# Column sums in three rounds: the sum over channel chunks moved from TensorE to the vector engine and POOL

## The chip, the cores and the metric

One core of a Trainium2 chip. The metric is the device time of one execution in microseconds, as the median of several runs.

## The reference, cut to what matters

A graph layer comes first (weighted neighbour means, two products, a norm). Then the feed-forward layer repeats one step 30 times on 3125 rows of 256 channels:

```python
def step(h, _):
    h = h + 0.01 * jnp.tanh(h)
    h = h * jax.nn.sigmoid(h)
    h = _layernorm(h, ln_w, ln_b)
    h = jnp.einsum('bsc,dc->bsd', h, W) + b
    return (h, None)
x, _ = jax.lax.scan(step, x, None, length=N_ITERS)
```

## The kernel before

The feed-forward rows lie transposed, channels on partitions, in 7 groups of 448 rows and two channel chunks of 128; 30 steps on 7 groups make 210 blocks, and 14 slots are unrolled in the loop body. In slot q TensorE makes the products of block q (line 913), the column sums of block q-2 (line 945: SiLU and squares, two chunks each, so four rounds of matmuls against a column of ones) and spreads the factors of block q-3 (line 785). ScalarE makes tanh of block q (line 471), SiLU and squares of block q-1 (lines 481, 489) and the squared means of block q-2 (line 494). The vector engine transposes the sums of block q-2 (line 749), adds tanh to block q (line 734) and normalizes block q-3 (lines 753 and 756: the full value and its fp16 high part). POOL makes the reciprocal roots of block q-2 (lines 387 to 392) and the fp16 low part of block q-4 (line 397). Each engine runs its own stream in this order, and semaphores counted by block hold the streams together.

Of the kernel before, what the change touches and what calls it, by code (L numbers as in the profile page):

```python
# [31 lines left out]
ALU = mybir.AluOpType  # L32
# [4 lines left out]
def gnn_ffn_kernel(nc, x, src, dst, edge_weight, w_self, w_neigh, gnn_bias, ln_w, ln_b, w_ffn, b_ffn, out):  # L37
# [35 lines left out]
    with ExitStack() as ctx:  # L73
# [57 lines left out]
        b100 = sb("b100", [128, KC])  # L131
        zero_col = sb("zero_col", [128, 1])
        stats = sb("stats", [128, 2, 128])
        mean2 = sb("mean2", [128, 2, GT])
        vstep = sb("vstep", [128, 2, GT])
        rstep = sb("rstep", [128, 2, GT])
# [18 lines left out]
        psZ = ps[:, 0:4, :]  # L155
        psF = ps[:, 4:6, :]
        psS = ps[:, 6, 0:128]


        s_dst = sem("dst_loaded")  # L160
# [53 lines left out]
        s_silu = [sem(f"silu_chunk_{c}_ready") for c in range(KC)]  # L214
        s_sq = sem("squares_ready")
        s_sum2 = sem("column_sums_ready")
        s_sums0 = sem("column_sums_cleared")
        s_eps = sem("epsilon_made")
        s_ve = sem("variances_with_epsilon")
# [53 lines left out]
        def wait_block(eng, s, q, d):  # L273

            if not isinstance(q, int) or q - d >= 0:
                eng.wait_ge(s, q - d + 1 if isinstance(q, int) else q + (1 - d))

        def stats_of(r, row):

# [53 lines left out]
        @block.gpsimd  # L333
        def _(pool):
            nc.gpsimd.memset(ident[:], 0.0).then_inc(s_pool, 1)
            pool.wait_ge(s_pool, 1)
            nc.gpsimd.affine_select(out=ident[:], in_=ident[:], compare_op=ALU.not_equal, fill=1.0, base=0,
                                    pattern=[[-1, 128]], channel_multiplier=1).then_inc(s_ident, 1)
            nc.gpsimd.memset(neighT[:, :, C:C + 1], 1.0 / (SHIFT * C)).then_inc(s_cst, 1)
            nc.gpsimd.iota(iota_f[:], pattern=[[1, SPAN]], base=0, channel_multiplier=0,  # L340
                           allow_small_or_imprecise_dtypes=True).then_inc(s_cst, 1)
            nc.gpsimd.memset(mhalf[:], -0.5).then_inc(s_cst, 1)
            nc.gpsimd.memset(eps4[:], LN_EPS).then_inc(s_eps, 1)

            pool.wait_ge(s_cst, 3)
            for g in range(NG):
                rows = rows_of(g)
                pool.wait_ge(s_var, g + 1)
                nc.gpsimd.tensor_tensor(rstd[:, rows], var[:, rows], mhalf[0:P, :], ALU.pow).then_inc(s_rec0, 1)
                pool.wait_ge(s_rec0, 2 * g + 1)  # L350
                nc.gpsimd.tensor_tensor(sd[:, rows], mv[:, rows, 0], rstd[:, rows], ALU.mult).then_inc(s_rec0, 1)
                pool.wait_ge(s_rec0, 2 * g + 2)
                nc.gpsimd.tensor_scalar(shift[:, rows], sd[:, rows], -1.0, SHIFT, ALU.mult, ALU.add).then_inc(s_rec, 1)

            pool.wait_ge(s_ln1w, 16 * NG)
            with pool.Fori(0, BODIES) as i:
                for seg in range(SEGS):

                    pool.wait_ge(s_idx, i * SEGS + (seg + 1))
                    pool.sem_inc(s_go, 1)  # L360
                    for r in range(seg * SEG, (seg + 1) * SEG):
                        nc.gpsimd.indirect_dma_start(  # L362
                            out=gath[:, r, :], out_offset=None, in_=ln1_dram[:, :],
                            in_offset=bass.IndirectOffsetOnAxis(ap=idx[:, r:r + 1], axis=0)).then_inc(s_g[r], 16)


            def layer_step(g):
                if g < NG:
                    pool.wait_ge(s_ss, (g + 1) * GT)
                    nc.gpsimd.tensor_scalar(ssq[:, rows_of(g)], ssq[:, rows_of(g)], EPS_NORM ** 2, None, ALU.max).then_inc(s_pool, 1)  # L370
                    pool.wait_ge(s_pool, g + 2)
                    nc.gpsimd.tensor_tensor(norm[:, rows_of(g)], ssq[:, rows_of(g)], mhalf[0:P, :], ALU.pow).then_inc(s_norm, 1)
                if 1 <= g <= NG:
                    n = g - 1
                    pool.wait_ge(s_var, NG + n + 1)
                    nc.gpsimd.tensor_tensor(rstd[:, rows_of(n)], var[:, rows_of(n)], mhalf[0:P, :], ALU.pow).then_inc(s_rstd1, 1)


            def bias_residual(g):
                pool.wait_ge(s_first, g + 1)  # L380
                nc.gpsimd.tensor_tensor(x_sb[:, rows_of(g), :], x_sb[:, rows_of(g), :],  # L381
                                        bff_bc[:, :].unsqueeze(1).broadcast_to([P, GT, C]), ALU.add).then_inc(s_xb, 1)

            def rstd_of(q, b, r):
                wait_block(pool, s_sumT, q, b)
                wait_block(pool, s_m2, q, b)
                nc.gpsimd.tensor_tensor(vstep[:, r, :], stats_of(r, 16), mean2[:, r, :], ALU.subtract).then_inc(s_v, 1)
                wait_block(pool, s_v, q, b)
                nc.gpsimd.tensor_tensor(vstep[:, r, :], vstep[:, r, :], eps4[:, :], ALU.add).then_inc(s_ve, 1)  # L389
                wait_block(pool, s_ve, q, b)  # L390
                wait_block(pool, s_fac, q, b + 2)
                nc.gpsimd.tensor_tensor(rstep[:, r, :], vstep[:, r, :], mhalf[:, :], ALU.pow).then_inc(s_rs, 1)  # L392

            def low_part(q, b, g):
                wait_block(pool, s_hn, q, b)
                wait_block(pool, s_hi, q, b)
                nc.gpsimd.tensor_tensor(loT[:, g, :, :], hnT[:, g, :, :], hiT[:, g, :, :], ALU.subtract).then_inc(s_lo, 1)  # L397

            def slot(q, i):
                if isinstance(q, int) and q in BIAS_AT:  # L400
                    bias_residual(BIAS_AT.index(q))
                if lagged(q, 2):
                    rstd_of(q, 2, (i - 2) % 2)
                if lagged(q, 4):
                    low_part(q, 4, (i - 4) % NG)

            pool.wait_ge(s_cst, 3)
            ffn_slots(slot, pool, layer_step)

        @block.scalar  # L410
        def _(act):
# [73 lines left out]
            def square_rows(q, i):  # L485
                for c in range(KC):
                    wait_block(act, s_silu[c], q, 1)
                wait_block(act, s_sum2, q, 3)
                nc.scalar.activation(sqT[:, (i - 1) % 2, :, :], sT[:, (i - 1) % NG, :, :], ACT.Square).then_inc(s_sq, 1)  # L489

            def square_means(q, b, r):
                wait_block(act, s_sumT, q, b)
# [18 lines left out]
        def _(dve):  # L511
# [239 lines left out]
            def normalize(q, b, r, g):  # L751
                wait_block(dve, s_fac, q, b)
                nc.vector.tensor_tensor(strips(hnT[:, g, :, :]), strips(sT[:, g, :, :]), factors(r), ALU.mult).then_inc(s_hn, 1)  # L753

            def high_part(q, b, r, g):
                nc.vector.tensor_tensor(strips(hiT[:, g, :, :]), strips(sT[:, g, :, :]), factors(r), ALU.mult).then_inc(s_hi, 1)  # L756

# [8 lines left out]
            def slot(q, i):  # L766
                if isinstance(q, int) and q == 0:
                    nc.vector.memset(psS, 0.0).then_inc(s_sums0, 1)
                if lagged(q, 2):
                    sums_to_columns(q, 2, (i - 2) % 2)  # L770
                if lagged(q, 0):
                    sum_u(q, i)
                else:
                    result(q - K_LAST, 0)
                    result(q - K_LAST, 1)
                if lagged(q, 3):
                    normalize(q, 3, (i - 3) % 2, (i - 3) % NG)
                    high_part(q, 3, (i - 3) % 2, (i - 3) % NG)

            ffn_slots(slot, dve, layer_step)  # L780
# [2 lines left out]
        def _(pe):  # L783
# [147 lines left out]
                                              start=(m == 0), stop=(m == len(TERMS) - 1))  # L931
                mm.then_inc(s_zr, 1)

            def column_sums(q, b, r, g):

                if isinstance(q, int) and q == b:
                    pe.wait_ge(s_sums0, 1)
                wait_block(pe, s_sq, q, b)
                wait_block(pe, s_sumT, q, b + 1)
                parts = [(src, row, c) for src, row in ((sT[:, g, :, :], 0), (sqT[:, r, :, :], 1)) for c in range(KC)]  # L940
                for n, (src, row, c) in enumerate(parts):
                    nodes = src[:, c, :].rearrange("p (b j i) -> p j b i", j=GT, i=PJ)
                    for j in range(GT):
                        o = psS[32 * j:32 * j + 32, :].rearrange("p (b y) -> p b y", y=32)[:, :, 0:PJ]
                        mm = nc.tensor.matmul(o, ones_c[:, row, :], nodes[:, j, :, :],  # L945
                                              start=(n == 0), stop=(n == len(parts) - 1), tile_position=(0, 32 * j))
                mm.then_inc(s_sum2, 1)
# [17 lines left out]
            def slot(q, i):  # L965
                main(q, i, 0)
                main(q, i, 1)
                if lagged(q, 2):
                    column_sums(q, 2, (i - 2) % 2, (i - 2) % NG)
                if lagged(q, 3):  # L970
                    spread_factors(q, 3, (i - 3) % 2)

# [25 lines left out]
```

## Time and profile before

| what | value |
|---|---|
| time, median of 3 runs | 1392.59 us (1391.55 to 1393.03) |
| profiled execution: its own time, its span | 1393.2 us, 1391.0 us |
| busy share of the span: PE, DVE, ACT, POOL | 88%, 69%, 55%, 80% |
| chain that ended last: PE products L913, POOL gathers L362, PE column sums L945 | 32%, 19%, 13% |
| column sums L945, matmuls on SiLU (numT) | x3360, 125.2 us busy |
| tanh and SiLU of one chunk, ACT L471 and L481 (128x448) | 626 ns, 657 ns |
| squares of both chunks, ACT L489 (128x896) | 950 ns |

The shares are of the whole span. The graph layer takes roughly the first 40% of it, the feed-forward steps the rest. In the tables "gath" also names the buffers that reuse its space (tanh sums, squares, low parts), "numT" the SiLU rows, "iota_f" the fp16 high parts and "work" the normalized rows.

### The profile page before, as it was taken

How to read it: one execution, taken by the hardware profiler on the slowest of the kernel's cores; microseconds unless marked ns; L12 is line 12 of the kernel's file. 1: busy time of each engine (PE TensorE's matmuls, PEld its weight loads, DVE VectorE, ACT ScalarE, POOL GpSimd, SP SyncE). 2: the span in 40 equal slices, each digit the busy share in tenths (PEclk: the TensorE clock that was granted, in tenths of full speed). 3: DMA queues.
4: the chain of work that ended last, by engine and by line, in shares of the span. 5: the costliest groups of instructions: out<-in, count | busy, mean ns of one | idle time of the engine just before them, and what ended most of it. 6: DMA issues, size and time to landing. Idle time of an engine off the chain costs nothing.

```text
span 1391.0 us, 35022 instructions
## 1 busy us (share of the span) xinstructions
PE 1228.1 (88%) x12112; PEld 896.4 (64%) x12113; DVE 960.5 (69%) x1832; ACT 759.6 (55%) x1428; POOL 1106.6 (80%) x1291
## 2 busy tenths in 40 slices
PE   0778888887887787599999999999999999999997
PEld 0777777776776776456666666666666666666657
DVE  8443433333333346788888888888888888888886
ACT  4100000000000003788888888888888888888882
POOL 4777777777777772598888888888888888888896
PEclk9955555555555559799999999999999999999999
DMA  8333333333333330000000000000000000000003
GB/s 239 107 106 105 105 107 107 105 105 107 106 105 105 107 106 9 1 2 2 0 0 0 0 0 0 0 0 0 0 0 0 0 0 0 0 0 0 0 1 93
DMA packets 24244, 63.65 MB, mean 46 GB/s; under 512 B 7561, under 2 KB 9268, under 8 KB 24150
## 3 DMA queue, kind: packets, MB, share of 16 engines
q0 software_dynamic: 18816, 51.41, 12.9%
q1 hardware_dynamic: 4894, 10.72, 2.6%
q10 hardware_dynamic: 442, 0.65, 0.2%
q14 instruction: 77, 0.63, 0.1%
q8 instruction: 15, 0.25, 0.1%
HBM read 56.33 MB, written 6.41 MB: 45 GB/s over the span
## 4 chain that ended last, share of the span: by engine, by line
PE 62%; POOL 21%; issue 9%; DVE 5%; DMA 2%; DVEq 1%; ACT 0%; POOLq 0%; ACTq 0%
PE ps L913 32%; POOL gath L362 19%; PE ps L945 13%; PE ps L785 9%; PE ps L840 5%; PE ps L929 1%; PE ps L854 1%; DMA gath<-ln_scratch,idx 1%; DMA x_sb<-in_x_dram 1%; DVE x_sb L701 1%; POOL x_sb L381 1%; DVE y_sb L694 1%; POOL rstep L392 1%; PE ps L888 1%; DVE st L705 1%
## 5 line engine op out<-in xcount | busy, mean ns | idle before, releaser
L362 POOL DMA_INDIRECT gath<-ln_scratch,idx x392 | 372.0, 949 | 126.2 <-issue 120.1
L840 PE MATMUL ps<-onehot,gath 128*128 128x64 f32 x1568 | 338.1, 402 | 93.5 <-DVE onehot L634 68.7
L840 PEld LDWEIGHTS ps<-onehot,gath 128*128 128x128 f32 x1568 | 329.9, 314 | 111.7 <-DVE onehot L634 81.7
L397 POOL TENSOR_TENSOR gath<-work,iota_f 128x896 f16<-128x896 f32 x210 | 398.9, 1900 | 0.6 <-DVE iota_f L756 0.6
L913 PE MATMUL ps<-iota_f,w 128*128 128x448 f16 x1624 | 373.5, 352 | 0.0
L471 ACT ACTIVATE gath<-ps,bcol 128x448 f32<-128x448 f32 x406 | 254.1, 626 | 95.3 <-PE ps L913 95.3
L446 ACT COPY lnT<-ps 128x224 f32<-128x224 f32 x28 | 9.7, 346 | 456.0 <-PE ps L785 456.0
L481 ACT ACTIVATE numT<-gath,bcol 128x448 f32<-128x448 f32 x406 | 246.6, 657 | 0.0
L913 PEld LDWEIGHTS ps<-iota_f,w 128*128 128x128 f16 x1624 | 158.9, 98 | 113.5
L753 DVE TENSOR_TENSOR work<-numT,ps 128x896 f32<-128x896 f32 x210 | 224.9, 1071 | 2.8 <-PE ps L785 2.8
L392 POOL TENSOR_TENSOR rstep<-vstep,mhalf 128x4 f32<-128x4 f32 x210 | 211.9, 1009 | 18.7 <-POOL vstep L389 4.4
L756 DVE TENSOR_TENSOR iota_f<-numT,ps 128x896 f16<-128x896 f32 x210 | 225.5, 1074 | 0.0
L734 DVE TENSOR_TENSOR gath<-ps,gath 128x896 f32<-128x896 f32 x210 | 221.1, 1053 | 2.5 <-ACT gath L471 2.5
L913 PE MATMUL ps<-gath,w 128*128 128x448 f16 x812 | 219.9, 352 | 0.0
L489 ACT ACTIVATE gath<-numT 128x896 f32<-128x896 f32 x210 | 199.4, 950 | 1.3 <-issue 0.3
L640 DVE TENSOR_TENSOR numT<-numT,ps 128x128 f32 x196 | 56.4, 288 | 177.0 <-PE ps L840 176.6
L634 DVE TENSOR_SCALAR onehot<-iota_f,dstT,wT 128x64 f32<-128x64 f32 x394 | 108.7, 330 | 91.5 <-issue 83.2
L785 PE MATMUL ps<-ident,rstep 128*128 128x128 f32 x840 | 137.0, 286 | 6.4 <-POOL rstep L392 6.3
L749 DVE STREAM_TRANSPOSE stats<-ps 128x128 f32<-128x128 f32 x210 | 66.5, 317 | 103.9 <-PE ps L945 103.9
L945 PE MATMUL ps<-numT,ones_c 128*32 128x112 f32 x3360 | 125.2, 267 | 8.7 <-ACT gath L489 8.7
L945 PEld LDWEIGHTS ps<-numT,ones_c 128*32 128x32 f32 x3360 | 74.0, 109 | 85.4 <-issue 80.5
L913 PEld LDWEIGHTS ps<-gath,w 128*128 128x128 f16 x812 | 79.5, 98 | 74.2
(118 smaller groups left out, 917.7 us busy)
## 6 DMA issues: line engine op xcount, KB each, us to landing
gath<-ln_scratch,idx POOLq DMA_INDIRECT x392, 2.7
ln_scratch<-work SPq DMA_DIRECT2D x7, 448.0 KB, 6.2
x_sb<-in_x_dram SPq DMA_DIRECT2D x7, 384.0 KB, 7.6
out_dram<-x_sb SPq DMA_DIRECT2D x7, 384.0 KB
x_sb<-in_x_dram ACTq DMA_DIRECT2D x7, 60.0 KB, 8.1
out_dram<-x_sb SPq DMA_DIRECT2D x7, 60.0 KB
w_raw<-in_L_gnn_W_self_dram SPq DMA_DIRECT2D x1, 256.0 KB, 11.6
w_raw<-in_L_gnn_W_neigh_dram SPq DMA_DIRECT2D x1, 256.0 KB, 11.9
```

The source lines that it names most:

```text
L362: nc.gpsimd.indirect_dma_start(out=gath[:, r, :], out_offset=None, in_=ln1_dram[:, :], in_offset=bass.IndirectOffsetOnAxis(ap=idx[:, r:r + ...
L392: nc.gpsimd.tensor_tensor(rstep[:, r, :], vstep[:, r, :], mhalf[:, :], ALU.pow).then_inc(s_rs, 1)
L397: nc.gpsimd.tensor_tensor(loT[:, g, :, :], hnT[:, g, :, :], hiT[:, g, :, :], ALU.subtract).then_inc(s_lo, 1)
L471: nc.scalar.activation(uT[:, i % 2, c, :], psZ[:, (i % 2) * KC + c, 0:B], ACT.Tanh, bias=zero_col[:, 0:1] if first else bcol[:, c:c + 1], ...
L481: nc.scalar.activation(sT[:, (i - 1) % NG, c, :], uT[:, (i - 1) % 2, c, :], ACT.Silu, bias=zero_col[:, 0:1] if first else bcol[:, c:c + 1] ...
L734: nc.vector.tensor_tensor(uT[:, i % 2, :, :], psZ[:, (i % 2) * KC:(i % 2 + 1) * KC, 0:B], uT[:, i % 2, :, :], ALU.add).then_inc(s_u, 1)
L753: nc.vector.tensor_tensor(strips(hnT[:, g, :, :]), strips(sT[:, g, :, :]), factors(r), ALU.mult).then_inc(s_hn, 1)
L756: nc.vector.tensor_tensor(strips(hiT[:, g, :, :]), strips(sT[:, g, :, :]), factors(r), ALU.mult).then_inc(s_hi, 1)
L785: return nc.tensor.transpose(o, i, ident[0:n, 0:n])
L840: mm = nc.tensor.matmul(psB[:, j % 2, c * W:(c + 1) * W], rows, onehot[:, j % 2, h, :], start=(h == 0), stop=(h == 1))
L913: mm = nc.tensor.matmul(psZ[:, (i % 2) * KC + d, 0:B], w16[:, wp, c, d * 128:(d + 1) * 128], (loT if part else hiT)[:, g, c, :], start=(n ...
L945: mm = nc.tensor.matmul(o, ones_c[:, row, :], nodes[:, j, :, :], start=(n == 0), stop=(n == len(parts) - 1), tile_position=(0, 32 * j))
```

## The change

In blocks with an even number (of 14), ScalarE squares the second chunk into a PSUM bank and the first into SBUF; the vector engine, between its two normalizations, adds the two into one 128x448 tile, and TensorE sums that tile in one round in place of two. In blocks 3, 7 and 11 of 14, POOL adds the two chunks of SiLU at the head of its slot, and TensorE sums that tile in one round, after the squares. Four of 14 blocks are as before.

```diff
@@ -131,6 +131,7 @@
         b100 = sb("b100", [128, KC])
         zero_col = sb("zero_col", [128, 1])
         stats = sb("stats", [128, 2, 128])
+        pair = sb("pair", [128, B])
         mean2 = sb("mean2", [128, 2, GT])
         vstep = sb("vstep", [128, 2, GT])
         rstep = sb("rstep", [128, 2, GT])
@@ -155,6 +156,7 @@
         psZ = ps[:, 0:4, :]
         psF = ps[:, 4:6, :]
         psS = ps[:, 6, 0:128]
+        psQ = ps[:, 7, 0:B]
 
 
         s_dst = sem("dst_loaded")
@@ -214,6 +216,8 @@
         s_silu = [sem(f"silu_chunk_{c}_ready") for c in range(KC)]
         s_sq = sem("squares_ready")
         s_sum2 = sem("column_sums_ready")
+        s_sqp = sem("square_pairs_added")
+        s_sp = sem("silu_pairs_added")
         s_sums0 = sem("column_sums_cleared")
         s_eps = sem("epsilon_made")
         s_ve = sem("variances_with_epsilon")
@@ -275,6 +279,14 @@
             if not isinstance(q, int) or q - d >= 0:
                 eng.wait_ge(s, q - d + 1 if isinstance(q, int) else q + (1 - d))
 
+        def adds_squares(i):
+
+            return i % UNROLL in (0, 2, 4, 6, 8, 10, 12)
+
+        def adds_silu(i):
+
+            return i % UNROLL in (3, 7, 11)
+
         def stats_of(r, row):
 
             return stats[:, r, :].rearrange("p (b y) -> p b y", y=32)[:, :, row]
@@ -381,6 +393,16 @@
                 nc.gpsimd.tensor_tensor(x_sb[:, rows_of(g), :], x_sb[:, rows_of(g), :],
                                         bff_bc[:, :].unsqueeze(1).broadcast_to([P, GT, C]), ALU.add).then_inc(s_xb, 1)
 
+            def add_silu(q, i):
+
+                if adds_silu(i - 1):
+                    for c in range(KC):
+                        wait_block(pool, s_silu[c], q, 1)
+                    wait_block(pool, s_sum2, q, 4)
+                    nc.gpsimd.tensor_tensor(pair[:, :], sT[:, (i - 1) % NG, 0, :], sT[:, (i - 1) % NG, 1, :], ALU.add).then_inc(s_sp, 1)
+                else:
+                    pool.sem_inc(s_sp, 1)
+
             def rstd_of(q, b, r):
                 wait_block(pool, s_sumT, q, b)
                 wait_block(pool, s_m2, q, b)
@@ -399,6 +421,8 @@
             def slot(q, i):
                 if isinstance(q, int) and q in BIAS_AT:
                     bias_residual(BIAS_AT.index(q))
+                if lagged(q, 1):
+                    add_silu(q, i)
                 if lagged(q, 2):
                     rstd_of(q, 2, (i - 2) % 2)
                 if lagged(q, 4):
@@ -486,7 +510,12 @@
                 for c in range(KC):
                     wait_block(act, s_silu[c], q, 1)
                 wait_block(act, s_sum2, q, 3)
-                nc.scalar.activation(sqT[:, (i - 1) % 2, :, :], sT[:, (i - 1) % NG, :, :], ACT.Square).then_inc(s_sq, 1)
+                if adds_squares(i - 1):
+                    wait_block(act, s_sqp, q, 3)
+                    nc.scalar.activation(psQ, sT[:, (i - 1) % NG, 1, :], ACT.Square)
+                    nc.scalar.activation(sqT[:, (i - 1) % 2, 0, :], sT[:, (i - 1) % NG, 0, :], ACT.Square).then_inc(s_sq, 1)
+                else:
+                    nc.scalar.activation(sqT[:, (i - 1) % 2, :, :], sT[:, (i - 1) % NG, :, :], ACT.Square).then_inc(s_sq, 1)
 
             def square_means(q, b, r):
                 wait_block(act, s_sumT, q, b)
@@ -752,6 +781,14 @@
                 wait_block(dve, s_fac, q, b)
                 nc.vector.tensor_tensor(strips(hnT[:, g, :, :]), strips(sT[:, g, :, :]), factors(r), ALU.mult).then_inc(s_hn, 1)
 
+            def add_squares(q, i):
+
+                if adds_squares(i - 1):
+                    wait_block(dve, s_sq, q, 1)
+                    nc.vector.tensor_tensor(sqT[:, (i - 1) % 2, 0, :], psQ, sqT[:, (i - 1) % 2, 0, :], ALU.add).then_inc(s_sqp, 1)
+                else:
+                    dve.sem_inc(s_sqp, 1)
+
             def high_part(q, b, r, g):
                 nc.vector.tensor_tensor(strips(hiT[:, g, :, :]), strips(sT[:, g, :, :]), factors(r), ALU.mult).then_inc(s_hi, 1)
 
@@ -775,6 +812,9 @@
                     result(q - K_LAST, 1)
                 if lagged(q, 3):
                     normalize(q, 3, (i - 3) % 2, (i - 3) % NG)
+                if lagged(q, 1):
+                    add_squares(q, i)
+                if lagged(q, 3):
                     high_part(q, 3, (i - 3) % 2, (i - 3) % NG)
 
             ffn_slots(slot, dve, layer_step)
@@ -931,15 +971,24 @@
                                               start=(m == 0), stop=(m == len(TERMS) - 1))
                 mm.then_inc(s_zr, 1)
 
-            def column_sums(q, b, r, g):
+            def column_sums(q, i, b, r, g):
 
                 if isinstance(q, int) and q == b:
                     pe.wait_ge(s_sums0, 1)
                 wait_block(pe, s_sq, q, b)
                 wait_block(pe, s_sumT, q, b + 1)
-                parts = [(src, row, c) for src, row in ((sT[:, g, :, :], 0), (sqT[:, r, :, :], 1)) for c in range(KC)]
-                for n, (src, row, c) in enumerate(parts):
-                    nodes = src[:, c, :].rearrange("p (b j i) -> p j b i", j=GT, i=PJ)
+                silu = [(sT[:, g, c, :], 0, None) for c in range(KC)]
+                squares = [(sqT[:, r, c, :], 1, None) for c in range(KC)]
+                if adds_squares(i - b):
+                    squares = [(sqT[:, r, 0, :], 1, s_sqp)]
+                if adds_silu(i - b):
+                    parts = squares + [(pair[:, :], 0, s_sp)]
+                else:
+                    parts = silu + squares
+                for n, (rows, row, added) in enumerate(parts):
+                    if added:
+                        wait_block(pe, added, q, b)
+                    nodes = rows.rearrange("p (b j i) -> p j b i", j=GT, i=PJ)
                     for j in range(GT):
                         o = psS[32 * j:32 * j + 32, :].rearrange("p (b y) -> p b y", y=32)[:, :, 0:PJ]
                         mm = nc.tensor.matmul(o, ones_c[:, row, :], nodes[:, j, :, :],
@@ -966,7 +1015,7 @@
                 main(q, i, 0)
                 main(q, i, 1)
                 if lagged(q, 2):
-                    column_sums(q, 2, (i - 2) % 2, (i - 2) % NG)
+                    column_sums(q, i, 2, (i - 2) % 2, (i - 2) % NG)
                 if lagged(q, 3):
                     spread_factors(q, 3, (i - 3) % 2)
 
```

## Rows read from the trace of the kernel before

**Rows 1.** Chain of waits, 990 to 1010 us: start us, us, what.

```profile
991.48 0.90 PE ps L945 x32
992.38 0.58 PE ps L785 x4
992.96 2.27 PE ps L913 x12
```

**Rows 2.** Timeline, 1000 to 1011.5 us: start us, us, engine line, operands, count.

```profile
1004.61 0.95 ACT L489 ACTIVATE gath<-numT 128x896 f32<-128x896 f32 x1
...
1004.93 1.07 DVE L753 TENSOR_TENSOR work<-numT,ps 128x896 f32<-128x896 f32 x1
...
1006.30 1.91 POOL L397 TENSOR_TENSOR gath<-work,iota_f 128x896 f16<-128x896 f32 x1
1006.42 0.35 PEld L945 LDWEIGHTS ps<-numT,ones_c 128*32 128x32 f32 x16 [0.37 <-issue]
```

**Rows 3.** Windows, 1000 to 1100 us: busy us of each engine (instructions), clock.

```profile
core 0: us, PE busy (x) PEld busy (x) DVE busy (x) ACT busy (x) POOL busy (x), PEclk, DMA share, GB/s
...
1000.00:1100.00 100.00, 100.00 (x1263) 60.88 (x1263) 87.76 (x108) 88.22 (x161) 87.10 (x108) 1.00 0.00 0
```

## The prediction

> From about 600 us on, the kernel is the feed-forward stage, and there TensorE alone sets the end. Its block is 0.90 us of column sums, 0.58 us of spreading and 2.27 us of products, 3.75 us together, with no other engine in the chain [rows 1]. The other three are busy only about 87 to 88% of the same time, some 3.3 us of each block [rows 3].
>
> The four rounds of column sums cost 0.90 us, so 0.225 us each [rows 1]. The change takes one round from half of the 210 blocks and from 3 of 14 others: 105 + 45 = 150 rounds. All of it lies on the chain, up to 150 x 0.225 = 34 us. TensorE's mean block would be 3.75 - 0.16 = 3.59 us.
>
> What is added must fit under that. The vector engine's 896-wide operation is 1.07 us [rows 2]; half the width is an estimated 0.55 us, in every second block: 3.29 + 0.28 = 3.57 us. POOL's subtraction is 1.90 us [rows 2], so its sum of half the width is about 0.95 us, 3.27 + 0.20 = 3.47 us. ScalarE splits a 0.95 us square into two chunk-wide ones, about 0.15 us more in a mean block. So the vector engine comes within 1% of TensorE.
>
> The new relay also has to be in time. The squares now end at 1005.56 [rows 2]; split, they end near 1005.8. The vector engine reaches the sum after its normalization, at about 1006.0, and ends it near 1006.55. TensorE starts the block's column sums at 1006.42 [rows 2], a little earlier in a shorter block, but its two rounds on SiLU come first, so the squares are needed near 1006.65. That holds narrowly; I take 4 to 5 us off for waits.
>
> The strongest way to the other side: the squares come late through ScalarE and the vector engine, and TensorE waits 0.4 us in each of the 105 blocks, 42 us against 34 saved, some 1401 us.
>
> I forecast 1363 us, range 1357 to 1377; faster 0.88, within 0.2% 0.05, slower 0.07.

## The result, and the profile after

The change hardly moves the time.

| | median | lowest to highest | runs |
|---|---|---|---|
| before | 1393.03 us | 1391.48 to 1396.61 us | 13 |
| after | 1390.71 us | 1388.79 to 1392.43 us | 13 |

The ratio is 0.998, with a 95% interval of 0.997 to 0.9989: a gain of 2.3 us, where 30 were forecast. The profiled execution took 1389.26 us, its span is 1387.4 us (before 1393.2 and 1391.0 us).

The windows of the kernel after, with the columns of [rows 3]:

```profile
1000.00:1100.00 100.00, 97.45 (x1135) 57.81 (x1136) 94.87 (x123) 90.79 (x175) 93.50 (x114) 1.00 0.00 0
```

TensorE now idles 2.5% of a stretch in which it was busy all the time. The vector engine is at 94.9%, POOL at 93.5%; neither is full. The granted clock is at its upper level, as before.

The chain of waits of the kernel after, 1004 to 1013 us (start us, us, what):

```profile
1003.98 0.48 PE ps L994 x20
1004.46 0.58 PE ps L825 x4
1005.04 2.28 PE ps L953 x12
...
1007.88 1.13 ACT numT L505 x2
...
1009.24 0.06 POOL pair L402
1009.30 1.03 issue
1010.32 0.20 POOL vstep L409
...
1010.60 0.20 POOL vstep L411
...
1010.88 1.03 POOL rstep L414
...
1011.96 0.65 PE ps L825 x4
```

In [rows 1] the chain stays on TensorE. Now it leaves it: through SiLU on ScalarE (L505) to POOL's sum of SiLU (L402, whose time stands mostly under "issue"), from there to the reciprocal roots (L409 to L414), and back to TensorE where it spreads them (L825). No row of the vector engine is in it.

The groups of the page, first before, then after (the last column is the idle time of TensorE just before them, and what ended it):

```profile
L785 PE MATMUL ps<-ident,rstep 128*128 128x128 f32 x840 | 137.0, 286 | 6.4 <-POOL rstep L392 6.3
```

```profile
PE 1201.6 (87%) x10912; PEld 865.6 (62%) x10913; DVE 1009.2 (73%) x1937; ACT 774.3 (56%) x1533; POOL 1150.7 (83%) x1336
...
L825 PE MATMUL ps<-ident,rstep 128*128 128x128 f32 x840 | 137.4, 286 | 28.8 <-POOL rstep L414 28.8
```

This is the balance of the whole change. TensorE's busy time fell from the 1228.1 us of the page before to 1201.6, by 26.5 us. Its wait for the roots grew from 6.3 to 28.8 us, by 22.5. What is left is 4.0 us, and the span fell by 3.6.

### The profile page after: what moved, and what is told of

Its sections match the earlier page's. It is cut to its first block, busy times and chain, and to the rows that moved or that the text cites. A ratio compares the mean times of both kernels' runs of the same rounds, so it can differ in the third digit from the quotient of the medians.

```text
span 1387.4 us, 33310 instructions
## 1 busy us (share of the span) xinstructions
PE 1201.6 (87%) x10912; PEld 865.6 (62%) x10913; DVE 1009.2 (73%) x1937; ACT 774.3 (56%) x1533; POOL 1150.7 (83%) x1336
## 4 chain that ended last, share of the span: by engine, by line
PE 48%; POOL 25%; issue 14%; ACT 5%; DVE 4%; DMA 1%; DVEq 1%; POOLq 1%; ACTq 0%
PE ps L953 26%; POOL gath L374 19%; PE ps L825 8%; PE ps L994 7%; PE ps L880 5%; ACT numT L505 4%; POOL rstep L414 3%; PE ps L894 1%; PE ps L969 1%; DMA x_sb<-in_x_dram 1%; DVE y_sb L723 1%; POOL vstep L411 1%; DVE x_sb L730 1%; POOL vstep L409 1%; DMA gath<-ln_scratch,idx 1%
## 5 line engine op out<-in xcount | busy, mean ns | idle before, releaser
L419 POOL TENSOR_TENSOR gath<-work,iota_f 128x896 f16<-128x896 f32 x210 | 398.3, 1897 | 0.7 <-DVE iota_f L793 0.7
L505 ACT ACTIVATE numT<-gath,bcol 128x448 f32<-128x448 f32 x406 | 246.7, 657 | 0.0
L782 DVE TENSOR_TENSOR work<-numT,ps 128x896 f32<-128x896 f32 x210 | 225.0, 1072 | 6.1 <-PE ps L825 6.1
L414 POOL TENSOR_TENSOR rstep<-vstep,mhalf 128x4 f32<-128x4 f32 x210 | 212.3, 1011 | 17.5 <-POOL vstep L411 2.2
L825 PE MATMUL ps<-ident,rstep 128*128 128x128 f32 x840 | 137.4, 286 | 28.8 <-POOL rstep L414 28.8
L825 PEld LDWEIGHTS ps<-ident,rstep 128*128 128x128 f32 x840 | 86.7, 137 | 68.1 <-POOL rstep L414 37.0
L994 PE MATMUL ps<-numT,ones_c 128*32 128x112 f32 x2640 | 98.4, 267 | 7.4 <-ACT gath L516 3.8
L994 PE MATMUL ps<-gath,ones_c 128*32 128x112 f32 x2520 | 100.6, 262 | 1.1 <-ACT gath L518 0.7
```

Source lines behind the costliest of these rows:

```text
L505: nc.scalar.activation(sT[:, (i - 1) % NG, c, :], uT[:, (i - 1) % 2, c, :], ACT.Silu, bias=zero_col[:, 0:1] if first else bcol[:, c:c + 1] ...
L825: return nc.tensor.transpose(o, i, ident[0:n, 0:n])
```

## The experiments

The main theory in the first three: POOL's sum of SiLU pushes the roots of its slot behind the moment at which TensorE wants to spread them. Rival 1: the relay of the squares, from ScalarE through the vector engine to TensorE, is late. Rival 2: POOL has too much work as such, wherever it is put.

### The squares alone

```diff
         def adds_silu(i):
-            return i % UNROLL in (3, 7, 11)
+            return i % UNROLL in ()
```

Expected: 

> Only the vector engine's sums of squares are kept; POOL adds nothing, so SiLU always has two rounds. Theory (POOL's sum at the head of its slot pushes the reciprocal roots behind the moment TensorE wants to spread them): no wait of the spreading for the roots, blocks alternate 3.56 and 3.75 us, 105 rounds of 0.19 us saved, 20 us, less 1 to 2 us at the ends: 1372 to 1376 us. Rival 1 (the relay of the squares through ScalarE and the vector engine loses the gain): about 1390 us or more, with waits ahead of the squares' round.

Measured: 1374.69 us against 1393.3, ratio 0.9858 (0.9835 to 0.9882). The chain of waits of this run, 1000 to 1012 us:

```profile
1001.75 0.71 PE ps L994 x24
1002.46 0.58 PE ps L825 x4
1003.04 2.27 PE ps L953 x12
1005.31 0.90 PE ps L994 x32
1006.22 0.58 PE ps L825 x4
1006.80 2.27 PE ps L953 x12
```

Three and four rounds alternate, 0.71 and 0.90 us, and the chain stays on TensorE. Between 620 and 1330 us TensorE waits for nothing, as before the change, and 105 x 0.19 = 20 us are nearly all there. Rival 1 falls; POOL's sums turn a gain of 18.6 us into 2.3.

### The sums of SiLU alone

```diff
         def adds_squares(i):
-            return i % UNROLL in (0, 2, 4, 6, 8, 10, 12)
+            return i % UNROLL in ()
```

Expected: 

> Only POOL's sums of SiLU in 3 of 14 blocks are kept; the squares stay on TensorE. Theory: each of the 45 blocks saves a round of 0.19 us and then waits for the roots, an estimated 0.25 us (0.97 us of slack before, a sum of 1.14 us): 1392 to 1400 us, not faster, with the wait of the spreading for the roots in 3 of 14 blocks. Rival 1 (the squares are at fault): 45 x 0.19 = 8.6 us faster, about 1384 us, and no such wait.

Measured: 1401.10 us against 1393.3, ratio 1.0052 (1.0033 to 1.0071). The group in which TensorE waits for the roots, in this run:

```profile
L825 PE MATMUL ps<-ident,rstep 128*128 128x128 f32 x840 | 137.8, 287 | 18.5 <-POOL rstep L414 18.5
```

The side was right, the size 1 us beyond the range given. The wait grew by 12.2 us over the 6.3 of before, against 45 x 0.19 = 8.6 us of rounds saved. These two give about 4 us of the 7.8. The chain of waits shows a further cost of each wait: a spreading that TensorE reaches without waiting adds 0.58 us to the chain, one that has waited 0.65. For 45 sums that is 3 us more, so about 7 of the 7.8 are accounted for.

### The sum behind the roots

```diff
-                if lagged(q, 1):
-                    add_silu(q, i)
                 if lagged(q, 2):
                     rstd_of(q, 2, (i - 2) % 2)
+                if lagged(q, 1):
+                    add_silu(q, i)
```

Expected: 

> The whole change, with POOL's sum of SiLU behind the reciprocal roots of its slot instead of ahead of them; the work of every engine is the same. Theory (the place of the sum is at fault): the waits for the roots shrink to at most 0.1 us, 150 rounds of 0.19 us are saved but for the ends: 1364 to 1371 us. Rival 2 (POOL's added load as such, 1.14 us in 3 of 14 blocks, whatever its place): the roots of the next slot come late by as much, and the time stays at 1385 to 1392 us.

Measured: 1407.01 us against 1393.3, ratio 1.0099 (1.0078 to 1.0119). Both expectations missed. The groups of this run in which TensorE could wait for POOL:

```profile
L825 PE MATMUL ps<-ident,rstep 128*128 128x128 f32 x840 | 137.5, 286 | 6.6 <-POOL rstep L414 6.6
...
L994 PE MATMUL ps<-pair,ones_c 128*32 128x112 f32 x360 | 18.0, 271 | 32.5 <-POOL pair L402 32.5
```

The wait for the roots is gone, as the theory had it (6.6 us, 6.3 before). But TensorE's round on POOL's sum now waits 32.5 us. The timeline of this run shows why:

```profile
1017.60 1.22 ACT L505 ACTIVATE numT<-gath,bcol 128x448 f32<-128x448 f32 x2
...
1019.61 1.01 POOL L414 TENSOR_TENSOR rstep<-vstep,mhalf 128x4 f32<-128x4 f32 x1
...
1020.58 1.14 POOL L402 TENSOR_TENSOR pair<-numT 128x448 f32<-128x448 f32 x1
...
1021.77 0.40 PE L994 MATMUL ps<-pair,ones_c 128*32 128x112 f32 x8 [0.66 <-POOL pair L402]
```

SiLU ends at 1018.82, and TensorE wanted the sum at 1021.77 - 0.66 = 1021.11, 2.3 us later. In that stretch POOL has to make the roots (1.6 us with their three operations) and the sum (1.14 us), 2.7 us together. The wait is not the whole price: a round that has waited adds 0.40 us to the chain in place of 0.19. The theory as it stood, that the order is at fault, was too narrow. With the sum first, as in the whole change, the roots are wanted 2.5 us after SiLU's end (1011.59 after 1009.10, in the timeline further below), and the two together do not fit into that either.

### The sum in two halves, and the sum two slots earlier

Two kernels keep POOL's work and TensorE's rounds, and take the sum out of that narrow stretch. For that they sum SiLU of an older block in part or in whole, so their row sums are not those of the reference: they are for timing alone. The first:

```diff
-                if adds_silu(i - 1):
+                half = 0 if adds_silu(i + 1) else 1 if adds_silu(i - 1) else None
+                if half is not None:
...
-                    wait_block(pool, s_sum2, q, 4)
-                    nc.gpsimd.tensor_tensor(pair[:, :], sT[:, (i - 1) % NG, 0, :], sT[:, (i - 1) % NG, 1, :], ALU.add).then_inc(s_sp, 1)
+                    wait_block(pool, s_sum2, q, 3)
+                    cols = slice(half * B // 2, (half + 1) * B // 2)
+                    nc.gpsimd.tensor_tensor(pair[:, cols], sT[:, (i - 1) % NG, 0, cols], sT[:, (i - 1) % NG, 1, cols], ALU.add).then_inc(s_sp, 1)
```

Expected: 

> The whole change, but POOL makes each sum of SiLU as two halves of 224 columns, at the head of two slots that are two apart (6 of 14 slots with half a sum in place of 3 with a whole one), from the SiLU that is at hand then (blocks b-2 and b in place of b): POOL's work and TensorE's rounds stay, the row sums of those columns are an older block's. Theory (a whole sum of 1.14 us and the roots do not fit between SiLU and TensorE's pass): half a sum, an estimated 0.6 to 0.7 us, delays the roots to about 11.4 in a slot where they are wanted at 11.5 (us, last two digits), so hardly a wait is left: 1363 to 1373 us. Rival (POOL's load as such): no less load, so the time stays at 1385 to 1393 us.

Measured: 1380.63 us against 1393.22, ratio 0.9905 (0.9885 to 0.9925).

The second puts the whole sum behind the roots, under `if adds_silu(i + 1)` in place of `i - 1`, with the same wait for `s_sum2` as the first.

Expected: 

> The whole change, but POOL makes each sum of SiLU in one piece two slots earlier, behind the roots of that slot, from the SiLU at hand then (block b-2 in place of b, so those row sums are an older block's): POOL's work is the same, and neither the roots of its slot nor TensorE's round of it have to wait for it. Only the next slot's roots start later, an estimated 0.5 us against 0.55 us of slack. Theory (the place, two deadlines in one slot): waits of 0.15 us at most, 1364 to 1374 us. Rival (POOL's load as such): 1385 to 1393 us.

Measured: 1379.64 us against 1393.22, ratio 0.9896 (0.9874 to 0.9918). The same group of the page, in the second kernel:

```profile
L825 PE MATMUL ps<-ident,rstep 128*128 128x128 f32 x840 | 136.9, 286 | 15.5 <-POOL rstep L414 13.8
```

Both lie between the two expectations. With the same work on POOL the time is 10 to 11 us below that of the whole change, and in the second kernel the wait for the roots falls from 28.8 to 13.8 us. How much of the loss is the place is read from one pass of the loop (14 blocks, from spreading to spreading, near 1000 us). It takes 52.57 us before the change, 52.14 with the whole change and 51.37 in the second kernel; with ten rounds of 0.19 us less and no wait it would be 50.67. So the earlier place gives back 0.77 of the 1.47 us that are lost, about half. The rest stays, as the timeline of the second kernel shows:

```profile
1013.45 1.01 POOL L414 TENSOR_TENSOR rstep<-vstep,mhalf 128x4 f32<-128x4 f32 x1
1014.42 1.14 POOL L402 TENSOR_TENSOR pair<-numT 128x448 f32<-128x448 f32 x1
1015.53 1.89 POOL L419 TENSOR_TENSOR gath<-work,iota_f 128x896 f16<-128x896 f32 x1
...
1017.38 0.19 POOL L409 TENSOR_TENSOR vstep<-stats,mean 128x4 f32<-128x4 f32 x1
...
1017.93 1.02 POOL L414 TENSOR_TENSOR rstep<-vstep,mhalf 128x4 f32<-128x4 f32 x1
...
1019.08 0.65 PE L825 MATMUL ps<-ident,rstep 128*128 128x128 f32 x4 [0.21 <-POOL rstep L414]
```

From roots to roots POOL needs 4.48 us here (1013.45 to 1017.93). TensorE's blocks of 3.56 and 3.75 us come faster, and the spreading at 1019.08 has waited 0.21 us. In every place that was tried the sum of 1.14 us made TensorE wait: for the roots behind it, for the roots of the next slot, or for the sum itself. Rival 2 is thus true for about half: not as an engine that is full, but as one stream that had no room for 1.14 us more within one slot.

## Why the prediction was wrong

**The main cause.** POOL's sums of SiLU take back what the change saves, because they delay the reciprocal roots: the factors of the normalization, which POOL makes in every slot (the stretch of the loop for one block) and TensorE spreads over the rows. With the sums of squares alone the kernel took 1374.7 us against 1393.3; with POOL's sums of SiLU beside them, in 3 of 14 blocks, it took 1390.7 against 1393.0. Over the whole run TensorE waited 28.8 us for the roots, 6.3 us before the change; its busy time fell by 26.5 us, and 22.5 of them went into that wait. Between 620 and 1330 us, clear of the entry into the stage and of its end, TensorE waited for nothing before the change; after it, it waited for the roots 41 times, 17.4 us in all. The operations of the other engines hardly got longer: the vector engine's normalization took 1071 ns in the mean before and 1072 after, POOL's low part 1900 and 1897, its roots 1009 and 1011.

How it comes about is read from POOL's stream. Before the change the timeline has, in one slot:

```profile
1005.33 1.01 POOL L392 TENSOR_TENSOR rstep<-vstep,mhalf 128x4 f32<-128x4 f32 x1
...
1007.33 0.65 PE L785 MATMUL ps<-ident,rstep 128*128 128x128 f32 x4
```

The roots were ready at 1006.34, and TensorE spread them at 1007.33: 1.0 us of slack. After the change, in a slot with a sum of SiLU:

```profile
1007.88 1.22 ACT L505 ACTIVATE numT<-gath,bcol 128x448 f32<-128x448 f32 x2
...
1009.00 0.19 ACT L523 ACTIVATE mean<-stats 128x4 f32<-128x4 f32 x1
...
1009.23 1.14 POOL L402 TENSOR_TENSOR pair<-numT 128x448 f32<-128x448 f32 x1 [0.21 <-issue]
...
1010.32 0.20 POOL L409 TENSOR_TENSOR vstep<-stats,mean 128x4 f32<-128x4 f32 x1
...
1010.88 1.02 POOL L414 TENSOR_TENSOR rstep<-vstep,mhalf 128x4 f32<-128x4 f32 x1
...
1011.96 0.65 PE L825 MATMUL ps<-ident,rstep 128*128 128x128 f32 x4 [0.37 <-POOL rstep L414]
```

The sum waits for SiLU, which ends at 1009.10, and the roots stand behind it in POOL's stream: they are ready at 1011.90, 2.8 us after SiLU. TensorE, whose column sums are a round shorter, wants them at 1011.59 and stands still for 0.37 us. The 41 waits between 620 and 1330 us are 0.42 us each in the mean, more than twice the 0.19 us that a sum saves. Each costs 0.07 us on top, as a spreading that has waited adds 0.65 us to the chain and another one 0.58. The Trainium skill, in "PSUM — Partial Sum Buffer" under "Engine vs sequencer instructions", calls the queues of ScalarE, VectorE and GpSimd strict FIFO. The trace agrees: the squared means that the roots are made from were there at 1009.19 (L523), but their first operation starts at 1010.32, as the sum ends.

**POOL judged by its mean load: the step that failed.** The forecast spread POOL's sum over all blocks, 3.27 + 0.20 = 3.47 us against 3.59 us of TensorE, and took that as room enough. The mean was not far off: POOL is busy 93.5% of a block that takes 3.72 us in the mean, so 3.48 us. But the sum comes in one piece at the head of a slot, ahead of work that TensorE needs about 1 us after it was ready. The forecast checked the timing of the squares in this way, and never that of the roots.

**The sum's length.** It was put at half of a subtraction of twice the width, 0.95 us; it took 1.14 us. Halves of 224 columns took 0.66 us, so the second 224 columns cost 0.48 us, which leaves an estimated 0.18 us that do not depend on the width. The Trainium skill, "GPSIMD Engine Reference", "3.1 Elementwise — side-by-side cycle accounting", gives about 2.6 cycles an element for two inputs; at its 1.2 GHz that is an estimated 2.17 ns. The trace agrees: 0.48 us over 224 columns are 2.1 ns each.

**The worth of a round.** Forecast at 0.225 us, a quarter of 0.90. The sums with a round less take 0.71 us, so a round is worth 0.19 us, and 150 of them 28 us in place of 34.

**The squares: right.** The forecast let them be in time narrowly, and named their lateness as the strongest way to a slower kernel. With the squares' change alone no wait for them shows in the steady blocks, and 18.6 of 105 x 0.19 = 20 us were gained. ScalarE's two half squares took 0.55 and 0.56 us against one of 0.95, so 0.08 us more in a mean block (0.15 forecast), and the vector engine's sum 0.61 us (0.55 forecast). That engine, forecast within 1% of TensorE, was busy 95 to 96% of the time and did not hold TensorE up. The rival named was the wrong one of the two relays.

**What was tried against it.** With POOL's sum moved behind the roots the wait for the roots went back to 6.6 us, but TensorE then waited 32.5 us for the sum itself, and the kernel took 1407.0 us: SiLU is 2.3 us ahead of the round that needs the sum, and roots and sum take 2.7 us. With the sum made two slots earlier, from an older block, it took 1379.6 us, with 13.8 us of waits for the roots; in two halves, one of them from an older block, 1380.6 us. (Their row sums are not the reference's; they are for timing alone.) A pass of the loop, 14 blocks, took 52.14 us with the whole change, 51.37 with the sum two slots earlier, and would take an estimated 50.67 with ten rounds of 0.19 us less than the 52.57 of before and no wait. So the place of the sum is about half of the loss, and the other half is that POOL's one stream had no room for 1.14 us more in one slot. None of these came out ahead of 1374.7 us, the kernel without any sums of SiLU on POOL.

**Left open.** The sums of SiLU alone made the kernel 7.8 us slower (1401.1 us). A pass of the loop took 52.88 us there and 52.57 before: three waits of 0.17, 0.17 and 0.34 us and 0.07 us on top of each, against three rounds of 0.19 us saved. Fifteen passes make about 4.7 of the 7.8 us. The other 3 come from outside the steady passes. TensorE waited 3.1 us longer for the roots there than before the change; but other things differ there too, and how they add up stays open. One is the clock at the entry into the stage: TensorE had stood still for 3.4 us, the granted clock from 596 to 602 us was 0.50, the lower level of 1.2 GHz, and four products took 1.70 us. Before the change it had stood still for 2.6 us, the clock there was 1.00, and four products took 0.92 us. The lower clock stands there with the squares alone as well, so the sums of SiLU are not needed for it.

## What to carry to other kernels

Before work is moved to an engine with idle time, take one slot of that engine in order: what stands behind the new piece, when it is ready now, and when the bottleneck takes it. A mean load below the bottleneck's period says nothing on that; the slack of the results behind the new piece does, and here 1.0 us of slack, an estimated 0.8 with TensorE a round earlier, met a piece of 1.14 us. Where a change has two parts, time each alone: one was worth 18.6 us, the other took 16 back.

## What the runs showed that was not expected

The middle one of the three sums in a pass of the loop costs more than the other two. In the kernel after the change it starts 0.22 us after SiLU's end (1024.20 after 1023.98), the others 0.13 us after it, and TensorE's wait for the roots behind it is 0.53 us against 0.37. It comes back in every pass seen between 1000 and 1100 us; its cause stays open.
